# Key copies that start on the high parts and take the low parts last

## The chip, the cores and the metric

One core of a Trainium2 chip runs the whole program. The metric is the device time of one execution in microseconds (us). Its engines are called as in the profile: PE (TensorE), ACT (ScalarE), DVE (VectorE), POOL (GpSimd), SP (SyncE, which here issues nearly all DMA transfers).

## The reference

Two transformer layers over a batch of B = 32 items with T = 56 query rows of width C = 128 and 16 heads, and a context of J = 1500 rows per item. What matters here is the cross-attention of each layer, which reads the context of every item:

```python
xs = _layernorm(src, ln2_g, ln2_b)                 # layer 0 only; layer 1 takes the context as it is
k2, v2 = (_heads(t) for t in jnp.split(xs @ ed_wkv, 2, axis=-1))
q2 = _heads(xq @ ed_wq)
wei2 = jax.nn.softmax(jnp.einsum('bhtd,bhjd->bhtj', q2, k2) * scale, axis=-1)
ed_out = _merge(jnp.einsum('bhtj,bhjd->bhtd', wei2, v2)) @ ed_wproj + ed_bproj
```

Layer 1 does the same with other weights, a bias on queries, keys and values, and a layer norm behind it.

## The kernel before

Cross-attention runs item by item, 32 items in layer 0 and 32 in layer 1 (`cross_attention`, called twice). Each engine has its own program for an item, written by hand in a fixed order (`tensor_step`, `scalar_step`, `vector_step`, `gpsimd_step`, `sync_step`), and the engines meet at semaphores. Work for up to three items is in flight: while item b is scored, the keys of item b+1 are finished and copied, those of item b+2 are begun, and the context of a later item is loaded.

The way of a key block of item q, in the order in which it happens:

- `load` (L155) brings the context of an item from DRAM into c_raw, 125 partitions of 12 rows each, 750 KB in one DMA. In layer 0 it is issued first in `sync_step`, behind a wait on `normed`. In layer 1 it is issued last, by `load_after_transposes`, behind a wait for PE's transposes (`transposed`).
- PE transposes the context (L1089) and projects it in three pieces of 500 columns (L1103, `project_keys`). ACT writes each piece as a rounded high part k_hi (L1057, `high_keys`, semaphore `k_hi_done`), and DVE writes what the rounding lost as k_lo (L999, `low_keys`, `k_lo_done`). Pieces 0 and 1 come late in the step of item q-2, piece 2 at the start of the step of item q-1.
- SP copies them in `copy_keys` (L937) with 12 DMAs of 187.5 KB each, SBUF to SBUF, into k_op[u], the operand of the score matmuls: rows 0 to 31 hold the high part, 32 to 63 the low part, 64 to 95 the high part again, each for the four head groups g. All 12 count up one semaphore, `copied`.
- SP then issues 12 small copies of the queries of the next item but one (L947), and the load.

Who waits for `copied`: `high_keys` and `low_keys` for piece 0 of the next item but one, since they overwrite k_hi and k_lo (both exist once, k_op twice), and `score` of the item's first tile. On ACT, `high_keys` of piece 0 stands between the exponentials (L1041) of tiles 10 and 11, and the scores of the next item (L1146) wait for the score slot that the exponential of tile 11 frees.

```python
    def high_keys(act, q, a, first):
        act.wait_ge(m["k_projected"], 3 * q + a + 1)
        if a == 0 and not first:
            act.wait_ge(m["copied"], CPY * q)
    ...
    def load_after_transposes(sp, q, u):
        sp.wait_ge(m["transposed"], 2 * (q - 1))
        load(sp, q, u)
```

Of the kernel before, what the change touches and what calls it, by code (L numbers as in the profile page):

```python
# [862 lines left out]
def cross_attention(nc, s, own, ps, ctx, layer, c0, t):  # L863
# [11 lines left out]
    ctxT, k_hi, k_lo, k_op, v_op = t["ctxT"], t["k_hi"], t["k_lo"], t["k_op"], t["v_op"]  # L875
# [3 lines left out]
    m = c0["m"]  # L879
# [34 lines left out]
    def slot(b, k):  # L914

        return PROLOGUE_SLOTS + ITEM_SLOTS * b + k
# [12 lines left out]

    def copy_keys(sp, q, u, first):  # L930
        sp.wait_ge(m["k_hi_done"], 3 * (q + 1))
        sp.wait_ge(m["k_lo_done"], 3 * (q + 1))
        if not first:
            sp.wait_ge(m["slot_read"], slot(q - 2, TILE_SLOT[NT - 1]) + 1)
        for part, src in enumerate((k_hi, k_lo, k_hi)):
            for g in range(G):
                sp.dma_start(k_op[u][32 * part:32 * part + 32, g, :].bitcast(F32),  # L937
                             src[32 * g:32 * g + 32, :].bitcast(F32)).then_inc(m["copied"], 16)
# [355 lines left out]
    def sync_step(sp, b, u, first, kind, more):  # L1294
        if layer == 0 and more:
            sp.wait_ge(m["normed"], b + 2)
            load(sp, b + 3, 1 - u)
        if kind != "last":
            copy_keys(sp, b + 1, 1 - u, first)
        if kind == "full":  # L1300
            copy_queries(sp, b + 2, u, False)
# [15 lines left out]
    with nc.Block() as block:  # L1317
        @block.sync
        def _(sp):
            copy_queries(sp, FIRST, 0, layer == 0)  # L1320
            if layer == 0:
                sp.wait_ge(m["transposed"], 2)
                load(sp, 2, 0)
                copy_keys(sp, 0, 0, True)
            copy_queries(sp, FIRST + 1, 1, layer == 0)
            if layer == 1:
                load_after_transposes(sp, FIRST + 2, 0)
                load_after_transposes(sp, FIRST + 3, 1)
            for b in range(FIRST, LOOPED.start):
                sync_step(sp, b, b % 2, b == 0, "full", True)  # L1330
                if layer == 1:
                    load_after_transposes(sp, b + 4, b % 2)
            with sp.Fori(LOOPED.start, LOOPED.stop, 2) as b:
                for u in range(2):
                    sync_step(sp, b + u, u, False, "full", True)
                    if layer == 1:
                        load_after_transposes(sp, b + u + 4, u)
            for b in range(LOOPED.stop, LAST + 1):
                sync_step(sp, b, b % 2, False, kind_of(b), b + 3 <= LAST)
                if layer == 1 and b + 4 <= LAST:  # L1340
                    load_after_transposes(sp, b + 4, b % 2)
                if layer == 0 and b >= LAST - 2 and b < LAST:
                    sp.wait_ge(m["normed"], b + 2)
                    load(sp, b + 3, 1 - b % 2)
# [392 lines left out]
```

## Time and profile before

| | |
|---|---|
| median of 3 runs | 1818.72 us (1818.62 to 1823.92) |
| profiled execution, its own time | 1829.41 us |
| its span, first to last instruction | 1826.9 us |
| mean granted clock of TensorE | 0.970 |
| PE / DVE / ACT / POOL busy | 92% / 72% / 62% / 34% of the span |
| DMA moved | 206.97 MB, mean 113 GB/s |

The cross-attention of layer 0 lies between 265 and 984 us of the span and that of layer 1 between 1047 and 1780 us, roughly. The busy shares are averages over all stages. What an item costs is read from the distance between the same instruction of two neighbouring items, and what a wait costs from how late the next item then starts. "SPq" in a row is an issue by SyncE: it tells when a DMA is issued, not when it lands.

### The profile page before, as it was taken

To read this page: it belongs to the slowest core of one execution; us is meant where nothing else is said; L and a number is where in the kernel's file an instruction comes from. 1 tells how busy PE (TensorE), PEld (TensorE's weight loads), DVE (VectorE), ACT (ScalarE), POOL (GpSimd) and SP (SyncE) were. 2 spreads that over 40 slices of the span, in tenths; PEclk is the share of its full clock that TensorE was granted. 3 is DMA by queue.
4 is the path that set the end of the run, shared out by engine and by line. 5 is a ranking of instruction groups with operands and counts; after the bars stand their busy time and mean duration, and the time that the engine had idled before them with its cause. 6 is when DMAs were issued, how large, how long until landed. Compare 5 with 4: busy or idle time off the path is not lost. (4 is left out here: it accounts for less than half of the span.)

```text
span 1826.9 us, 56971 instructions
## 1 busy us (share of the span) xinstructions
PE 1688.2 (92%) x20868; PEld 1354.7 (74%) x20868; DVE 1323.1 (72%) x3011; ACT 1125.2 (62%) x1483; POOL 624.8 (34%) x575
## 2 busy tenths in 40 slices
PE   4688869999999999999999889999999999999994
PEld 4544548778888888888887568888888888888873
DVE  3566558878888888888884657777777777777746
ACT  2256556666666666666666356666666666666651
POOL 1367545445555555555440301111111111111103
PEclk9889979999999999999999799999999999999988
DMA  3000046565555555566655066666666666666620
GB/s 93 1 0 0 1 103 141 123 132 138 138 138 138 138 138 139 137 138 140 137 124 131 17 144 135 139 138 138 139 135 137 139 137 138 138 138 140 133 54 21
DMA packets 92242, 206.97 MB, mean 113 GB/s; under 512 B 53533, under 2 KB 59453, under 8 KB 92157
## 3 DMA queue, kind: packets, MB, share of 16 engines
q1 hardware_dynamic: 90188, 204.85, 50.8%
q10 hardware_dynamic: 1968, 0.96, 0.2%
q8 instruction: 56, 0.92, 0.2%
q14 instruction: 30, 0.24, 0.0%
HBM read 51.83 MB, written 0.92 MB: 29 GB/s over the span
## 5 line engine op out<-in xcount | busy, mean ns | idle before, releaser
L1008 DVE TENSOR_REDUCE c_part_max<-ps 128x1 f32<-128x500 f32 x1344 | 829.2, 672 | 246.5 <-PE ps L1122 237.0
L1041 ACT ACTIVATE c_probs<-ps 125x896 f32<-125x896 f32 x768 | 701.8, 918 | 210.7 <-PE ps L1146 132.0
L1146 PEld LDWEIGHTS ps<-c_q_op,c_k_op 103*125 103x125 f32 x3072 | 429.6, 189 | 154.4 <-issue 65.2
L1122 PE MATMUL ps<-c_k_hi,c_q_blk 128*128 128x500 f32 x1344 | 506.7, 450 | 9.0 <-POOL c_q_blk L955 4.0
L1146 PE MATMUL ps<-c_q_op,c_k_op 103*125 103x224 f32 x3072 | 482.7, 286 | 27.5 <-ACT c_probs L1041 16.2
L965 POOL TENSOR_TENSOR c_q_op<-c_q_parts,quad_mask 96x224 fp32r<-96x224 f32 x256 | 135.1, 556 | 886.2 <-DMA c_q_parts<-oT_all 614.9
L1162 PE MATMUL ps<-c_probs,c_v_op 125*32 125x168 f32 (+1 forms) x12288 | 324.0, 262 | 0.0
L1162 PEld LDWEIGHTS ps<-c_probs,c_v_op 125*32 125x32 f32 x12288 | 284.3, 110 | 43.3 <-ACT c_probs L1041 14.9
L1122 PEld LDWEIGHTS ps<-c_k_hi,c_q_blk 128*128 128x128 f32 x1344 | 229.0, 193 | 84.0 <-DVE c_part_max L1008 55.8
L1103 PE MATMUL ps<-c_ctxT,wk 128*128 128x500 f32 x384 | 199.2, 603 | 3.5 <-ACT c_ctxT L1048 3.5
L1134 PE MATMUL ps<-wv,c_ctxT 128*125 128x128 f32 x1536 | 193.9, 276 | 0.7 <-ACT c_probs L1041 0.6
L1134 PEld LDWEIGHTS ps<-wv,c_ctxT 128*125 128x125 f32 x1536 | 182.5, 187 | 11.4 <-ACT c_probs L1041 1.1
L1071 ACT ACTIVATE c_v_op<-ps 125x1024 f32<-125x1024 f32 (+1 forms) x128 | 104.6, 818 | 102.7 <-PE ps L1134 102.7
L1048 ACT ACTIVATE c_ctxT<-ps 128x1000 f32<-128x1000 f32 x64 | 64.5, 1007 | 155.5 <-PE ps L1089 155.5
L955 POOL TENSOR_TENSOR c_q_blk<-q_hi,head_mask 128x896 fp32r<-128x896 f32 x64 | 107.9, 1686 | 3.5 <-POOLq L129 3.5
L999 DVE SCALAR_TENSOR_TENSOR c_k_lo<-ps,cols,c_k_hi 128x500 fp32r<-128x500 f32 x96 | 70.9, 739 | 48.1 <-ACT c_k_hi L1057 46.8
L182 POOL TENSOR_TENSOR c_rstd<-c_ve,minus_half 125x12 f32<-125x12 f32 x32 | 72.6, 2269 | 64.9 <-DVE c_ve L175 64.8
L979 POOL TENSOR_TENSOR c_xhat<-c_raw,c_mv 125x1536 f32<-125x1536 f32 x31 | 85.7, 2763 | 4.3
L983 POOL TENSOR_TENSOR c_xhat<-c_xhat,c_rstd 125x1536 f32<-125x1536 f32 x31 | 85.4, 2755 | 2.4
L1057 ACT ACTIVATE c_k_hi<-ps,cols 128x500 fp32r<-128x500 f32 x96 | 65.6, 683 | 32.6 <-PE ps L1103 21.0
L1023 DVE TENSOR_TENSOR c_q_op<-ps,ident 7x896 fp32r<-7x896 f32 x64 | 69.3, 1083 | 21.4 <-PE ps L1128 18.2
L163 DVE BATCH_NORM_STATS2 c_stats<-c_raw 125x6 f32<-125x128 f32 x384 | 82.4, 280 | 0.0
(139 smaller groups left out, 1346.8 us busy)
## 6 DMA issues: line engine op xcount, KB each, us to landing
c_k_op<-c_k_hi SPq DMA_DIRECT2D x512, 187.5 KB, 5.5
c_raw<-in_ctx_dram SPq DMA_DIRECT2D x64, 750.0 KB
c_k_op<-c_k_lo SPq DMA_DIRECT2D x256, 187.5 KB, 5.8
c_q_parts<-q_hi SPq DMA_DIRECT2D x512, 7.0 KB, 4.2
c_q_parts<-oT_all SPq DMA_DIRECT2D x256, 7.0 KB, 3.0
x_all<-in_x_dram SPq DMA_DIRECT2D x1, 896.0 KB, 4.7
out_dram<-p_yb SPq DMA_DIRECT2D x8, 112.0 KB, 1.9
w<-in_L_xattn_ff_w_dram ACTq DMA_DIRECT2D x1, 256.0 KB, 7.0
```

Of the source, the lines that this page charges most:

```text
L955: nc.gpsimd.tensor_tensor(q_blk[u][:, :, :], qT.unsqueeze(1).to_broadcast([C, H, T]), s["head_mask"][:, :].unsqueeze(2).to_broadcast([C, H ...
L965: nc.gpsimd.tensor_tensor(q_op[u][0:96, g, :, :], parts.unsqueeze(1).to_broadcast([96, GH, T]), s["quad_mask"][0:96, :].unsqueeze(2).to_br ...
L979: nc.gpsimd.tensor_tensor(xhat[u][:, :, :], raw[u][:, :, :], mv[u][:, :, 0:1].to_broadcast([JP, NT, C]), ALU.subtract).then_inc(m["centred ...
L983: nc.gpsimd.tensor_tensor(xhat[u][:, :, :], xhat[u][:, :, :], rstd[u][:, :].unsqueeze(2).to_broadcast([JP, NT, C]), ALU.mult).then_inc(m[" ...
L1008: nc.vector.tensor_reduce(part_max[:, i // 3, i % 3:i % 3 + 1], ps[:, 4 + i % 3, 0:JB], AX.X, ALU.max).then_inc(m["max_done"], 1)
L1041: nc.scalar.activation(probs[(NT * u + n) % NB][:, :].rearrange("p (a n) -> p a n", a=2), ps[0:JP, 2 * k:2 * k + 2, 0:2 * GT], ACT.Exp).th ...
L1071: nc.scalar.activation(v_op[u][:, 8 * part:8 * part + tiles, 0:H * VH].rearrange("p n (h e) -> p n h e", e=VH)[:, :, :, 0:D], ps[0:JP, 2 * ...
L1103: nc.tensor.matmul(ps[:, 4 + a, 0:JB], weights(q)[0][:, :], ctxT[:, JB * a:JB * a + JB], start=True, stop=True).then_inc(m["k_projected"], 1)
L1122: nc.tensor.matmul(ps[:, 4 + a, 0:JB], rows, k_hi[:, JB * a:JB * a + JB], start=True, stop=True).then_inc(m["max_scored"], 1)
L1134: mm = nc.tensor.matmul(ps[0:JP, 2 * k + n // 4 - 2 * part, C * (n % 4):C * (n % 4) + C], ctxT[:, JP * n:JP * n + JP], weights(q)[1][:, :] ...
L1146: mm = nc.tensor.matmul(ps[0:JP, 2 * k + g // 2, GT * (g % 2):GT * (g % 2) + GT], k_op[u][:, g, JP * n:JP * n + JP], q_op[u][:, g, :, :].r ...
L1162: mm = nc.tensor.matmul(ps[32 * g:32 * g + 32, 7, c0:c1], v_op[u][:, n, GH * VH * g + v0:GH * VH * g + v0 + 32], probs[(NT * u + n) % NB][ ...
```

## The change

`copy_keys` waits for the high parts alone before its first copies, issues the eight copies of the high part first (rows 0 to 31, then rows 64 to 95 of k_op), and waits for the low parts only in front of the last four (rows 32 to 63). Sources, destinations, sizes and the number of DMAs stay as they are. A line is added to the function, so that the lines behind it have numbers that are higher by one.

```diff
     def copy_keys(sp, q, u, first):
         sp.wait_ge(m["k_hi_done"], 3 * (q + 1))
-        sp.wait_ge(m["k_lo_done"], 3 * (q + 1))
         if not first:
             sp.wait_ge(m["slot_read"], slot(q - 2, TILE_SLOT[NT - 1]) + 1)
-        for part, src in enumerate((k_hi, k_lo, k_hi)):
+        for part, src in ((0, k_hi), (2, k_hi), (1, k_lo)):
+            if part == 1:
+                sp.wait_ge(m["k_lo_done"], 3 * (q + 1))
             for g in range(G):
                 sp.dma_start(k_op[u][32 * part:32 * part + 32, g, :].bitcast(F32),
                              src[32 * g:32 * g + 32, :].bitcast(F32)).then_inc(m["copied"], 16)
```

SP's queue before, at one item of the loop of layer 1, from the load behind one item's query copies to the query copies of the next. c_raw is the context, c_k_op the operand of the scores; a row's count is that of equal DMAs in a row.

```order
L155 ISA [waits c0_transposed]
L155 DMA c_raw<-in_ctx_dram 125x1536
L931 REGISTER_ALU
L934 ISA [waits c0_k_lo_done,c0_k_hi_done]
L937 DMA c_k_op<-c_k_hi 32x1500 [waits c0_slot_read]
L937 DMA c_k_op<-c_k_hi 32x1500 x3
L937 DMA c_k_op<-c_k_lo 32x1500 x4
L937 DMA c_k_op<-c_k_hi 32x1500 x4
L943 REGISTER_ALU
L947 ISA [waits c0_q_op_done]
```

The same place of SP's queue in the changed kernel:

```order
L155 ISA [waits c0_transposed]
L155 DMA c_raw<-in_ctx_dram 125x1536
L931 REGISTER_ALU
L933 ISA [waits c0_k_hi_done]
L938 DMA c_k_op<-c_k_hi 32x1500 [waits c0_slot_read]
L938 DMA c_k_op<-c_k_hi 32x1500 x7
L938 DMA c_k_op<-c_k_lo 32x1500 [waits c0_k_lo_done]
L938 DMA c_k_op<-c_k_lo 32x1500 x3
L944 REGISTER_ALU
L948 ISA [waits c0_q_op_done]
```

The wait on k_lo_done has moved behind eight copies, and the four copies of the low part have moved behind the last four of the high part. The load ahead of them, its wait on the transposes, and the query copies behind them stand where they stood. The programs of PE, DVE, ACT and POOL are the same but for line numbers.

## Rows read from the trace of the kernel before

**Rows 1.** The page: the span, and PE's busy time.

```profile
span 1826.9 us, 56971 instructions
PE 1688.2 (92%) x20868; PEld 1354.7 (74%) x20868; DVE 1323.1 (72%) x3011; ACT 1125.2 (62%) x1483; POOL 624.8 (34%) x575
```

**Rows 2.** Waits of SP's queue: us in total, times, longest us.

```profile
SPq L932 <- DVE c_k_lo L999: 230.5, 50, 9.8
...
SPq L155 <- PE ps L1089: 48.1, 27, 2.4
```

**Rows 3.** ACT's waits for key copies: whole span, then 1185 to 1742 us.

```profile
ACT c_k_hi L1057 <- DMA c_k_op<-c_k_hi: 19.4, 11, 7.8
...
ACT c_k_hi L1057 <- DMA c_k_op<-c_k_hi: 2.6, 7, 1.2
```

**Rows 4.** Timeline of an ordinary item of layer 1: start, length, instruction.

```profile
1582.69 0.27 SPq L155 DMA_DIRECT2D c_raw<-in_ctx_dram  x1
1586.75 3.51 SPq L937 DMA_DIRECT2D c_k_op<-c_k_hi  x4
...
1585.12 0.67 ACT L1057 ACTIVATE c_k_hi<-ps,cols 128x500 fp32r<-128x500 f32 x1
...
1604.48 0.68 ACT L1057 ACTIVATE c_k_hi<-ps,cols 128x500 fp32r<-128x500 f32 x1
...
1585.82 0.74 DVE L999 SCALAR_TENSOR_TENSOR c_k_lo<-ps,cols,c_k_hi 128x500 fp32r<-128x500 f32 x1 [0.88 <-ACT c_k_hi L1057]
```

**Rows 5.** Stretches of it: busy us by engine, clock, DMA share, GB/s.

```profile
1585.00:1587.00 2.00, 2.00 (x48) 1.78 (x50) 1.18 (x2) 1.99 (x4) 2.00 (x3) 1.00 0.32 132
1588.00:1592.00 4.00, 4.00 (x54) 3.59 (x47) 2.44 (x4) 1.81 (x2) 0.00 (x0) 1.00 1.00 213
```

**Rows 6.** Its last two key copies: first and last issue, and issue to landing.

```profile
L937 SPq DMA_DIRECT2D c_k_op<-c_k_hi x2: 590/592/595, 1594.5 to 1595.2; - x2
...
DMA to landing us min/median/max: 7.1/8.1/9.1
```

**Rows 7.** Timeline of an ordinary item of layer 0.

```profile
816.63 0.53 SPq L947 DMA_DIRECT2D c_q_parts<-oT_all  x1
817.80 0.27 SPq L155 DMA_DIRECT2D c_raw<-in_ctx_dram  x1
823.73 2.52 SPq L937 DMA_DIRECT2D c_k_op<-c_k_hi  x4
...
841.36 0.68 ACT L1057 ACTIVATE c_k_hi<-ps,kv_bias 128x500 fp32r<-128x500 f32 x1
```

**Rows 8.** Its last two key copies, as rows 6.

```profile
L937 SPq DMA_DIRECT2D c_k_op<-c_k_hi x2: 599/676/752, 830.4 to 831.1; - x2
...
DMA to landing us min/median/max: 6.3/6.4/6.4
```

**Rows 9.** Timeline of the longest such wait between 1185 and 1742 us.

```profile
1284.55 0.27 SPq L155 DMA_DIRECT2D c_raw<-in_ctx_dram  x1
1288.60 2.76 SPq L937 DMA_DIRECT2D c_k_op<-c_k_hi  x4
...
1307.37 0.27 SPq L155 DMA_DIRECT2D c_raw<-in_ctx_dram  x1
1312.38 2.52 SPq L937 DMA_DIRECT2D c_k_op<-c_k_hi  x4
...
1307.52 0.68 ACT L1057 ACTIVATE c_k_hi<-ps,cols 128x500 fp32r<-128x500 f32 x1 [1.20 <-DMA c_k_op<-c_k_hi]
...
1309.06 0.59 PE L1146 MATMUL ps<-c_q_op,c_k_op 103*125 103x224 f32 x3 [1.04 <-ACT c_probs L1041]
```

**Rows 10.** Timeline of an early item of layer 0 with a wait.

```profile
359.77 0.27 SPq L155 DMA_DIRECT2D c_raw<-in_ctx_dram  x1
362.98 1.17 SPq L937 DMA_DIRECT2D c_k_op<-c_k_hi  x2
...
383.34 0.68 ACT L1057 ACTIVATE c_k_hi<-ps,kv_bias 128x500 fp32r<-128x500 f32 x1 [2.76 <-DMA c_k_op<-c_k_hi]
```

## The prediction

> **What bounds the kernel now.** I began with the page. PE is busy for 1688.2 us of a span of 1826.9 us, 92% [rows 1]. So a change to SP's queue, which computes nothing, can only pay or cost where PE waits for what SP started. Next I read who waits for the key copies. ACT does, at the high part of the next keys: 19.4 us in 11 waits over the whole span, of which only 2.6 us in 7 waits lie between 1185 and 1742 us, in the steady part of layer 1 [rows 3]. Four waits with 16.8 us are left for the starts of the two layers. What SP waits for is much more, 230.5 us in 50 waits for the low part [rows 2], and that is the number that invites the change. But it is idle time of SP, and counts only if the last copy lands earlier and somebody waits for that landing.
>
> So I followed one item of each layer from issue to landing. In layer 0 the load is issued at 817.80 and the first key copy at 823.73 [rows 7]. The last copy is issued at 831.1 and lands 6.4 us later, at 837.5 [rows 8]. ACT wants to overwrite k_hi at 841.36 and does so without idle time [rows 7]: 3.9 us of slack. In layer 1 the load goes out at 1582.69, the first copy at 1586.75, and the high part of the next keys starts at 1604.48, again without idle time [rows 4]. The last copy, issued at 1595.2, lands after 9.1 us at 1604.3 [rows 6]. The slack is 0.2 us.
>
> Why does the same set of 12 copies take 837.5 - 823.73 = 13.8 us in layer 0 and 1604.3 - 1586.75 = 17.6 us in layer 1? Before the copies reach the DMA engines, their busy share is 0.32 at 132 GB/s [rows 5]: the load alone keeps some five of the 16 engines full. Once the copies are there, the share is 1.00 but the rate only 213 GB/s [rows 5]. Layer 0 has 5.93 us between load and first copy [rows 7], layer 1 has 4.06 us [rows 4]. So in layer 1 more of the load is still under way when the copies come, and those five engines must finish the load and then their part of each of the copies. **The last landing follows the load, and comes later the more of the load runs beside copies.** From load issue to last landing I get:
>
> - 19.7 us where the copies follow by 5.93 us [rows 7, 8],
> - 21.6 us where they follow by 4.06 us [rows 4, 6],
> - 23.0 us where they follow by 4.05 us (1307.52 - 1284.55, an item that ACT waited for) [rows 9],
> - 23.6 us where they follow by 3.21 us (383.34 - 359.77, ACT waited) [rows 10].
>
> Against the load, an earlier start of the copies goes with a later end, not an earlier one.
>
> The Trainium skill, "DMA: Bandwidth & Descriptors", section "Why a DMA increments its semaphore by 16 and not by 1", says that a DMA issued by SP runs on the largest number of engines up to 16 that divides its outer dimension, which for 125 partitions is 5. By that rule the share of a lone load should be 5/16 = 0.31; the trace's 0.32 agrees.
>
> **The change, step by step.**
>
> *The wait that goes.* In layer 1 the third high part ends at 1585.12 + 0.67 = 1585.79 and the third low part at 1585.82 + 0.74 = 1586.56 [rows 4]. The copies can be issued 0.77 us earlier. The same lag stands in every item of layer 1, and it is a little longer in layer 0.
>
> *The wait that comes.* It stands in front of the ninth copy, behind eight issues. Four copies take 2.5 to 3.5 us to issue [rows 4, 7], so the ninth is due at least 5 us after the first and the low part is ready after 0.77 us. The wait ends before it begins: nothing. If it did not, four copies, 12 query copies and the load would be queued behind it.
>
> *What else moves.* All 12 copies and the 12 query copies behind them start about 0.8 us earlier. POOL uses the query copies an item later. The load is the point. In layer 0 the last query copy ends at 816.63 + 0.53 = 817.16 and the load follows at 817.80 [rows 7], so SP's own work sets the load, and load and copies move together. Their distance stays 5.93 us, and the 3.9 us of slack hide it all. Without this slack it would be a gain of up to 0.8 us an item. In layer 1 the load waits for PE's transposes: 27 waits with 48.1 us [rows 2], so there it stays where it is. The distance shrinks from 4.06 to 3.29 us.
>
> *The price.* From the two ordinary items, 21.6 - 19.7 = 1.9 us of landing for 5.93 - 4.06 = 1.87 us of distance, 1.02 us per us. So 0.77 us costs 0.78 us of landing. Bounds: nothing, if a further overlap cost nothing, and from the item with 3.21 us, (23.6 - 21.6) / (4.06 - 3.21) = 2.35 us per us, hence 1.8 us. I take 1.02, since it comes from ordinary items of the steady parts; the early item may suffer from other things at the start.
>
> *The slack.* A wait of 1.20 us on ACT made the next item's scores wait 1.04 us where 0.16 is usual, so 0.88 us late; some 0.3 us are absorbed [rows 9]. An ordinary item then has 0.2 + 0.3 = 0.5 us, while seven of the some 24 items in the stretch (557 us at 22.8 us) already wait [rows 3] and have less than 0.3. I take 0.25 us for the mean, an estimate. Then 0.78 - 0.25 = 0.53 us are left over.
>
> *Where it goes next.* A late item partly cures the one behind it. In rows 9 the load went out at 1307.37, 22.82 us behind the previous one as if nothing had happened, since the transposes precede the stall, but the copies only at 1312.38, 5.01 us later. The distance has grown by 0.96 us, and the load is early against the new start. With a stall of 0.53 us the next landing comes 0.53 + 0.54 = 1.07 us earlier against need, and there is no stall; then it begins again. I count every second item: 27 x 0.53 / 2 = 7.2 us.
>
> *The starts.* Four waits of 16.8 us. Where the load is set by PE the landing comes 0.8 later, where SP sets it, 0.8 earlier; I cannot tell each from the rows, and take +0.8 us in sum, between -3.1 (4 x 0.77) and +3.1.
>
> Sum: +8.0 us. The profiled execution took 1829.4 us and has 2.5 us around its span; the median of the runs is 10.7 us lower. I put the sum on the median, 1818.7 + 8.0 = 1826.7 us. The 10.7 us may mean that ordinary runs have more slack here than the profiled one.
>
> **The rivals.**
>
> *B, the early start pays.* If the last landing followed the first copy, all waits would shrink by up to 0.77 us. Of 19.4 us in 11 waits, the five of over 0.6 us (the four at the starts, and 1.20) would give at most 0.77 each, 3.9 us, and the six small ones together the 1.4 us left of the 2.6. That is 5.3 us at most, 1813.4 us. For it: the 12 copies would be issued earlier, and for most engines that is an earlier end. Against it: the four distances above. It decides if the five loaded engines are not the last to finish. The Trainium skill, "DMA: Bandwidth & Descriptors", section "Rules for kernel authors", says to issue a DMA early and wait on its semaphore late; that rule speaks for this rival. The trace speaks against it in layer 1, where the load is in the way.
>
> *C, hidden.* The overlap costs less than 0.33 us per us, or ordinary runs have 0.6 us more slack: then nobody waits longer, and the starts cancel, 1818 to 1821 us. For it: the unprofiled runs are 10.7 us faster. Against it: seven items wait already.
>
> *D, worse.* The price is 2.35 us per us: 1.8 - 0.25 = 1.55 us every second item, 21 us, 1841 us with the starts. The early item speaks for it; rows 9, with 23.0 us at an ordinary distance, shows how much a landing scatters.
>
> **How the numbers follow.** The later landing as summed 0.45, C 0.33, B 0.12, D 0.10. Up to about 0.3% (5.5 us) a measurement here cannot tell from no change. B's full price is just at that bound, so faster gets 0.09. C, the weaker half of B and the weak end of the sum (a slope of 0.6 gives 0.21 / 2 x 27 = 3 us) give same 0.41; slower 0.50. The range reaches from most of B to most of D, 1815 to 1838 us. The likeliest case alone spans 1822 to 1832 us.
>
> **What the changed profile would show.** SP's first key copy 0.77 us earlier against the third high part; no wait of SP in front of the ninth. In layer 1 a distance of about 3.3 us between load and first copy, a landing some 22.4 us behind the load, and ACT's waits for copies between 1185 and 1742 us up from 2.6 us to about 10 (12 of 0.8 us, of which PE feels 0.5), in alternate items; in layer 0 no such wait. I am wrong if the distance shrinks and the landing does not come later (C), or if these waits get fewer (B).

## The result and the profile after

The changed kernel takes 1825.11 us (median of 20 runs, 1819.09 to 1829.47) against 1819.32 us for the kernel before in the same comparison (20 runs, 1815.87 to 1823.96). The ratio is 1.0028, 95% interval 1.0017 to 1.0039: slower by 0.3%, or 5 to 6 us.

The execution that the profile shows says it less plainly. First and last lines are the page's span and busy times of the changed kernel.

```profile
span 1824.6 us, 56921 instructions
...
PE 1682.2 (92%) x20868; PEld 1349.4 (74%) x20868; DVE 1321.2 (72%) x3011; ACT 1123.7 (62%) x1483; POOL 624.5 (34%) x575
```

Its span is 2.3 us shorter than the one in rows 1. That is because the profiled execution of the kernel before lost some 7.5 us in its first eight items: from the first to the ninth item's scores it took 189.9 us, and each of the 13 other profiles of this study, the changed kernel's among them, took 181.5 to 184.9 us. So I compare stretches. From the third to the thirty-first item of layer 1, 28 items, the first scores of these two items on PE start at these times, first before, then after (timeline of PE):

```profile
1102.16 0.36 PE L1146 MATMUL ps<-c_q_op,c_k_op 103*125 103x224 f32 x1 [0.15 <-issue]
1743.42 0.34 PE L1146 MATMUL ps<-c_q_op,c_k_op 103*125 103x224 f32 x1 [0.17 <-ACT c_ctxT L1051]
```

```profile
1096.23 0.36 PE L1147 MATMUL ps<-c_q_op,c_k_op 103*125 103x224 f32 x1 [0.15 <-issue]
1742.85 0.34 PE L1147 MATMUL ps<-c_q_op,c_k_op 103*125 103x224 f32 x1 [0.18 <-ACT c_ctxT L1052]
```

641.26 us have become 646.62: 5.4 us are lost in the steady part of layer 1. In layer 0, from the ninth to the last item, it is 525.3 before and 525.1 after.

The waits between 1185 and 1742 us of the changed kernel, ACT's and then SP's (us in total, times, longest), answer to rows 3 and rows 2.

```profile
ACT c_k_hi L1058 <- DMA c_k_op<-c_k_lo: 8.3, 12, 1.0
```

```profile
SPq L155 <- PE ps L1090: 66.4, 23, 3.4
SPq L933 <- ACT c_k_hi L1058: 55.7, 20, 3.2
```

ACT now waits 8.3 us for key copies where it waited 2.6 us. SP waits for the high parts instead of the low ones, and no row of it names the wait in front of the ninth copy. What it saved there it waits at the load, 66.4 us in 23 waits in this stretch alone, against 43.9 us in 23 waits in the same stretch before. That difference is no loss by itself: the load goes out when PE's transposes allow it, in both kernels.

Two neighbouring items show how it goes (timeline of SP, ACT and PE of the changed kernel); rows 4 and rows 9 are their counterparts.

```profile
1580.93 0.27 SPq L155 DMA_DIRECT2D c_raw<-in_ctx_dram  x1
1584.08 5.50 SPq L938 DMA_DIRECT2D c_k_op<-c_k_hi  x8
1589.62 2.50 SPq L938 DMA_DIRECT2D c_k_op<-c_k_lo  x4
...
1603.69 0.27 SPq L155 DMA_DIRECT2D c_raw<-in_ctx_dram  x1
1607.34 1.17 SPq L938 DMA_DIRECT2D c_k_op<-c_k_hi  x2
```

```profile
1583.28 0.68 ACT L1058 ACTIVATE c_k_hi<-ps,cols 128x500 fp32r<-128x500 f32 x1
...
1603.21 0.68 ACT L1058 ACTIVATE c_k_hi<-ps,cols 128x500 fp32r<-128x500 f32 x1 [0.58 <-DMA c_k_op<-c_k_lo]
...
1625.91 0.68 ACT L1058 ACTIVATE c_k_hi<-ps,cols 128x500 fp32r<-128x500 f32 x1
```

```profile
1581.65 0.36 PE L1147 MATMUL ps<-c_q_op,c_k_op 103*125 103x224 f32 x1 [0.16 <-issue]
1604.75 0.37 PE L1147 MATMUL ps<-c_q_op,c_k_op 103*125 103x224 f32 x1 [0.42 <-ACT c_probs L1042]
1627.77 0.36 PE L1147 MATMUL ps<-c_q_op,c_k_op 103*125 103x224 f32 x1 [0.15 <-issue]
```

The first copy follows the end of the third high part (1583.28 + 0.68 = 1583.96) by 0.12 us, and the load by 3.15 us instead of 4.06. The last copy, now one of the low part, lands 22.3 us behind the load (1603.2 - 1580.93). ACT stood idle for 0.58 us, and PE's next item is 23.10 us behind the last one. In the item that follows, the copies are 3.65 us behind the load, ACT does not wait, and then the pattern starts over: 12 waits in some 24 items. The item without a wait takes 23.02 us all the same, not 22.83. After a wait ACT is still behind in the next item, and the third high part there ends some 0.2 us late against PE's first scores.

Is it the load's five engines that finish last, as the prediction has it? The DMA share just before the last landing says so. First an ordinary item of the kernel before (landing at 1604.3), then the item above of the changed kernel (landing at 1603.2); columns as in rows 5:

```profile
1601.00:1603.00 2.00, 2.00 (x15) 1.69 (x14) 1.95 (x4) 1.38 (x2) 0.00 (x0) 1.00 0.34 69
```

```profile
1599.50:1601.50 2.00, 2.00 (x15) 1.70 (x14) 1.95 (x4) 1.72 (x2) 0.00 (x0) 1.00 0.34 75
```

The share has dropped from 1.00 to 0.34, about that of a lone load (0.32): the work of some five engines is left. That they are the load's five is not in these rows; the runs below that move or split the load bear it out.

### The profile page after: what moved, and what is told of

It is laid out like the page before. It is cut to its first block and busy times, and to the rows that moved or that the text cites. A ratio compares the mean times of both kernels' runs of the same rounds, so it can differ in the third digit from the quotient of the medians.

```text
span 1824.6 us, 56921 instructions
## 1 busy us (share of the span) xinstructions
PE 1682.2 (92%) x20868; PEld 1349.4 (74%) x20868; DVE 1321.2 (72%) x3011; ACT 1123.7 (62%) x1483; POOL 624.5 (34%) x575
```

## Experiments

All times below are medians with the ratio to the kernel before on the same chip. "28 items" is the stretch from the third to the thirty-first item of layer 1, as above; it is 641.3 us before and 646.6 us for the changed kernel.

**The order alone.** Both waits are put in front again, the order stays high, high, low.

```diff
         sp.wait_ge(m["k_hi_done"], 3 * (q + 1))
+        sp.wait_ge(m["k_lo_done"], 3 * (q + 1))
...
-            if part == 1:
-                sp.wait_ge(m["k_lo_done"], 3 * (q + 1))
```

(Against the changed kernel; `...` marks lines left out, here and below.)

> The new order of the copies (high, high, low) with both waits in front of the first copy, as before: the copies start when they did. Theory A (the copies start earlier against a load that does not move, more of the load runs beside them, and its engines finish later): nothing changes, within 2 us of the kernel before, ACT's waits for key copies in the steady part of layer 1 stay near 2.6 us. Rival O (it is the order: other rows of the operand are written while the load runs): 5 us slower, ACT's waits in alternate items as in the changed kernel.

1817.73 us, 0.9988 (0.9972 to 1.0004). The 28 items take 639.6 us, 1.7 us less than before, and ACT's waits for copies in the steady part almost vanish:

```profile
ACT c_k_hi L1057 <- DMA c_k_op<-c_k_lo: 0.2, 1, 0.2
```

The time is within the 2 us that I expected, but in the trace it is not nothing: the waits went from 2.6 to 0.2 us, and the mean landing from 21.9 to 21.6 us behind the load. The order is not the loss. In the steady part it helps; in the whole kernel a gain is not shown, since the interval includes 1.

**The early start alone.** Old order high, low, high, first four copies early.

```diff
-        for part, src in ((0, k_hi), (2, k_hi), (1, k_lo)):
+        for part, src in ((0, k_hi), (1, k_lo), (2, k_hi)):
```

> The early start without the new order: high, low, high, the first four copies wait for the high parts alone, and the wait for the low parts stands in front of the fifth. Theory A: as the changed kernel, 5 us slower than before, distance from load to first copy 3.1 us after a stall and 3.7 us after none, stalls in alternate items. Rival O (the order): within 2 us of before. Rival W (the wait in the middle of the copies costs): other than the changed kernel, since the wait stands 2.5 us behind the first copy instead of 5.

1838.16 us, 1.0106 (1.0084 to 1.0128): 19 us slower than before, where theory A had expected 5 and rival O no loss; both numbers missed. The 28 items take 653.4 us, 12.1 us more than before, and in the stretch of rows 3 ACT waits 14.5 us for copies instead of 2.6. One of its items (SP, then ACT), and the waits of that stretch:

```profile
1591.25 0.27 SPq L155 DMA_DIRECT2D c_raw<-in_ctx_dram  x1
1594.40 1.17 SPq L938 DMA_DIRECT2D c_k_op<-c_k_hi  x2
...
1614.24 0.68 ACT L1058 ACTIVATE c_k_hi<-ps,cols 128x500 fp32r<-128x500 f32 x1 [1.27 <-DMA c_k_op<-c_k_hi]
```

```profile
ACT c_k_hi L1058 <- DMA c_k_op<-c_k_hi: 14.5, 13, 1.7
```

At the same 3.15 us between load and first copy, the landing is 23.0 us behind the load, and 22.3 in the changed kernel. So the changed kernel is a large loss from the early start, with part of it given back by the order: 6.8 of 12.1 us over the 28 items. Theory A has the first, but knew nothing of the second. Two causes of the giving back remained: the order changes which rows of the operand are written behind one another, and from where they are read. Rival W, that the place of the wait for the low parts matters, also stood: here it is in front of the fifth copy, and in the changed kernel in front of the ninth.

**Destination or source.** The operand's rows are laid out high, high, low, and the query side to match. The copies read as in the changed kernel but write rows 0, 32 and 64 onwards in turn, as in the old order.

```diff
-        for part, src in ((0, k_hi), (2, k_hi), (1, k_lo)):
-            if part == 1:
+        for part, src in ((0, k_hi), (1, k_hi), (2, k_lo)):
+            if part == 2:
...
-        for part, src in enumerate((s["q_hi"], s["q_hi"], s["q_lo"])):
+        for part, src in ((0, s["q_hi"]), (2, s["q_hi"]), (1, s["q_lo"])):
...
```

> Changed kernel with the rows of the operand laid out high, high, low instead of high, low, high (the query side to match): the copies still start early and read high, high, low, but write rows 0 to 31, 32 to 63, 64 to 95 in turn, as in the early start with the old order. Theory P (what the new order gives back comes from the destination rows: rows 0 to 63 one behind the other are slow beside the load): as the early start with the old order, some 15 us or more slower than before, landings 22.9 us behind the load at a distance of 3.1 us. Rival S (it comes from the sources: k_hi read twice in a row, k_lo last): as the changed kernel, 5 us slower than before, landings 22.4 us behind the load.

1844.27 us, 1.0120 (1.0090 to 1.0151). The 28 items take 662.9 us. An item with the same distance as the two above:

```profile
1593.18 0.27 SPq L155 DMA_DIRECT2D c_raw<-in_ctx_dram  x1
1596.32 1.17 SPq L938 DMA_DIRECT2D c_k_op<-c_k_hi  x2
...
1616.70 0.68 ACT L1058 ACTIVATE c_k_hi<-ps,cols 128x500 fp32r<-128x500 f32 x1 [1.82 <-DMA c_k_op<-c_k_lo]
```

23.5 us behind the load, the worst of the three. With the sources of the changed kernel and the destinations of the old order it is at least as slow as the early start in the old order, so what the new order gives back comes from the destinations. Rival S falls, and so does W, since the wait stands in front of the ninth copy here too. The 28 items take 9.5 us more than with the old order early; this run also changes the rows and the order of the query copies, and what these 9.5 us come from was not tested.

**Alternating destinations.** The eight high copies go to rows 0 to 31 and rows 64 to 95 in turn, group by group.

```diff
-        for part, src in ((0, k_hi), (2, k_hi), (1, k_lo)):
-            if part == 1:
+        for part, src, g in [(p, k_hi, g) for g in range(G) for p in (0, 2)] + [(1, k_lo, g) for g in range(G)]:
+            if part == 1 and g == 0:
...
-            for g in range(G):
+            if True:
```

> Changed kernel with the eight high copies alternating between rows 0 to 31 and rows 64 to 95, group by group; the low ones last. Theory P (destination rows): landings come earlier than in the changed kernel, at most 22 us behind the load at a distance of 3.1 us, and the time is no slower than before, 1815 to 1820 us. Rival S (sources): as the changed kernel, 5 us slower than before.

1814.41 us, 0.9963 (0.9946 to 0.9981), 0.4% faster than the kernel before. The 28 items take 639.4 us and none waits, which is 1.9 us of the gain and no more than the order alone gave. At the start of layer 1 ACT's long wait is 5.3 us, where it was 7.8 before and 10.4 in the changed kernel. The same distance once more, and this time ACT has no idle time in front of the high part:

```profile
1567.35 0.27 SPq L155 DMA_DIRECT2D c_raw<-in_ctx_dram  x1
1570.50 5.81 SPq L938 DMA_DIRECT2D c_k_op<-c_k_hi  x8
...
1589.08 0.68 ACT L1058 ACTIVATE c_k_hi<-ps,cols 128x500 fp32r<-128x500 f32 x1
```

The landing is at most 21.7 us behind the load; the trace has no landing times for this kernel, so the start of the high part is the bound. DMA rates in the 6 us that begin 3.2 to 3.5 us behind the first copy, changed kernel and then this one (us, busy by engine, clock, DMA share, GB/s):

```profile
1587.30:1593.30 6.00, 6.00 (x44) 5.31 (x43) 4.87 (x9) 4.31 (x5) 0.00 (x0) 1.00 1.03 189
```

```profile
1574.00:1580.00 6.00, 6.00 (x46) 5.35 (x45) 5.14 (x9) 4.46 (x5) 0.00 (x0) 1.00 1.02 212
```

With all 16 engines busy in both, alternating moves 212 GB/s and the changed kernel 189. The Trainium skill, "SBUF — State Buffer", section "Door 1: The DMA port swizzle", says that partitions 0 to 63 share one half of the 16 DMA ports and 64 to 127 the other. The four orders of destinations agree with it. The same page, in the section "Can I just issue two DMAs to hit both halves?", says of two DMAs on different halves that they gain only 6% over a single one; here alternating instead of four and four gave 12% in this window. One thing changed beside the destinations: the groups are read in the order 0, 0, 1, 1 and so on instead of 0 to 3 twice, and no run separates the two.

**The load spread over more engines.** Each context load becomes two DMAs, of 112 and of 13 partitions (the waits for it count to twice the value, not shown in the cut). With the old waits of the kernel before, and with the change.

```diff
-    sp.dma_start(raw[:, :, :].rearrange("p n d -> p (n d)").unsqueeze(1),
-                 ctx.rearrange("b (p n) d -> p b (n d)", p=JP)[:, bass.ds(q, 1), :]).then_inc(loaded, 16)
+    for p0, p1 in ((0, 112), (112, JP)):
+        sp.dma_start(raw[p0:p1, :, :].rearrange("p n d -> p (n d)").unsqueeze(1),
+                     ctx.rearrange("b (p n) d -> p b (n d)", p=JP)[p0:p1, bass.ds(q, 1), :]).then_inc(loaded, 16)
```

> Kernel before, with each context load issued as two DMAs, partitions 0 to 111 and 112 to 124, so that it spreads over more engines than five. Theory A: no group of engines is left behind, the last key copy lands some 2 to 4 us earlier in layer 1 (less than 20 us behind the load), ACT's waits for copies in the steady part vanish, 3 to 6 us faster. Rival (the landing is set by all bytes in flight, not by the engines that hold the load): landings stay where they are, within 2 us of before.

> Changed kernel with the load split as in the other run. Theory A: the early start has nothing to collide with, so it costs nothing against the split load with the old waits, the two are within 2 us of each other and both 3 to 6 us faster than before. Rival (the early start costs by itself): 5 us slower than the split load with the old waits.

1803.90 us, 0.9921 (0.9899 to 0.9943), with the old waits, and 1804.68 us, 0.9921 (0.9900 to 0.9942), with the change. The 28 items take 639.4 and 639.3 us. The early start costs nothing once the load is spread. The gain is about three times what I expected: only 2 us of it are in the steady part, and some 10 us lie between the first and the third item of layer 1, which take 45.2 us instead of 54.7. The wait of 7.8 us in rows 3 stood there, behind two loads at once, and is gone. The split load in layer 1 with the old waits (SP and ACT; the last two copies; the DMA share with the load alone, and just before the last landing):

```profile
1561.84 0.83 SPq L156 DMA_DIRECT2D c_raw<-in_ctx_dram  x2
1565.89 2.48 SPq L938 DMA_DIRECT2D c_k_op<-c_k_hi  x4
...
1583.65 0.68 ACT L1058 ACTIVATE c_k_hi<-ps,cols 128x500 fp32r<-128x500 f32 x1
```

```profile
L938 SPq DMA_DIRECT2D c_k_op<-c_k_hi x2: 590/592/594, 1572.8 to 1573.4; - x2
...
DMA to landing us min/median/max: 5.3/5.4/5.4
```

```profile
1562.00:1565.00 3.00, 2.84 (x16) 1.87 (x15) 1.91 (x4) 2.86 (x6) 3.00 (x4) 1.00 0.79 219
...
1575.50:1577.50 2.00, 2.00 (x40) 1.55 (x43) 2.00 (x5) 0.97 (x2) 0.00 (x0) 1.00 1.02 201
```

The last copy lands at 1578.8, 12.9 us behind the first copy and 17.0 behind the load, where rows 4 and 6 have 17.6 and 21.6. The load alone fills 0.79 of the engines and moves 219 GB/s (this stretch begins with the issue's latency), against 0.32 and 132 in rows 5. Until shortly before the last landing all engines work now (1.02, where it was 0.34). The bytes in flight are the same, so the rival that they set the landing is out. And here the early start does what it was meant to do: the mean landing of the eighth to the twenty-ninth item goes from 17.1 us behind the load to 16.3. Nobody waits for it, so it gains nothing.

**The load split and the copies alternating.**

> The alternating copies with the context load split into partitions 0 to 111 and 112 to 124. Theory A: layer 1 has no wait for copies left, so nothing is gained over the split load alone: 0.992 of before, within 2 us of the split load with the old copies. If the copies' own rate matters at the starts, up to 3 us faster than that.

1804.56 us, 0.9902 (0.9874 to 0.9929). The intervals of the three kernels with a split load overlap; a further gain is not shown.

**The copies later still, in layer 1.**

```diff
         sp.wait_ge(m["k_lo_done"], 3 * (q + 1))
+        if layer == 1:
+            sp.wait_ge(m["max_done"], NM * q + 1)
```

> Kernel before, but in layer 1 the key copies also wait for the first maximum of the item, some 0.7 us later still. Theory A: the distance from load to first copy grows from 4.06 to some 4.7 us, the last copy lands about 0.5 us or more earlier against the load, ACT's waits for copies in the steady part fall from 2.6 us to under 1, and the kernel is 1 to 3 us faster by starting its copies later. Rival B (the last landing follows the first copy): 0.7 us more wait in most items of layer 1, up to 10 us slower.

1822.08 us, 1.0007 (0.9992 to 1.0022). ACT's waits for copies are gone from the steady part, and the 28 items take 639.6 us, 1.7 us less than before. The mean landing is 21.3 us behind the load instead of 21.9, 0.6 us earlier for a start 0.5 us later: in the trace a later start is the better one, and rival B, with up to 10 us of loss, is out. One distance between load and first copy, 4.57 us:

```profile
1575.00 0.27 SPq L155 DMA_DIRECT2D c_raw<-in_ctx_dram  x1
1579.57 2.63 SPq L939 DMA_DIRECT2D c_k_op<-c_k_hi  x4
```

The whole kernel did not get measurably faster, against the 1 to 3 us that I expected. From the first to the third item of layer 1 it took 1.4 us more than before, a difference of the size by which profiles scatter there; a gain of 1.7 us, 0.1%, is in any case under what the comparison resolves.

**The load behind the copies, in layer 1.** `load_after_transposes` is called behind `copy_keys` of the next item instead of behind `copy_queries`, with the old waits and with the change.

```diff
             copy_keys(sp, b + 1, 1 - u, first)
+        if layer == 1 and (not isinstance(b, int) or FIRST < b <= LAST - 3):
+            load_after_transposes(sp, b + 3, 1 - u)
...
```

The cut leaves out the three calls behind the steps that this one replaces.

> Kernel before, but in layer 1 each context load is issued behind the 12 key copies of the next item instead of in front of them (the two loads at the start of the layer stay). Theory A: the last key copy lands some 13 us behind the first as in layer 0, 4 us of slack in every item, no wait of ACT for copies in the steady part, and part of the 7.8 us wait at the start goes too: 3 to 8 us faster. Rival: the load then lands late for DVE or PE, or the query copies behind it for POOL: slower.

> Changed kernel with the load of layer 1 behind the key copies. Theory A: the early start has no load to collide with, so it costs nothing: within 2 us of the kernel before with the load behind. Rival (the early start costs by itself): 5 us slower than that.

1820.24 us, 0.9995 (0.9979 to 1.0011), and 1819.59 us, 0.9990 (0.9976 to 1.0004). No wait for copies in the steady part, 28 items in 639.4 and 639.2 us. With no load in front of them, copies that start early cost nothing. I expected 3 to 8 us of gain; the steady part gives 1.9 us, and the start of the layer, with its two loads in front, is no better than it was (54.2 and 57.7 us for two items, against 54.7).

**The change in one layer only.** The wait for the low parts is in front in the other layer; the order is new in both.

> The change in layer 0 alone; layer 1 waits for both parts and then copies in the new order. Theory A: in layer 0 SP's own work sets the load, load and copies move together, and 3.9 us of slack hide the landing: within 2 us of before, or faster by up to 2 us by the start of layer 0. Rival (the loss is not that of layer 1): 3 us slower or more.

1816.82 us, 0.9981 (0.9964 to 0.9997). No loss in layer 0. Since the order alone has 0.9988, a gain of layer 0 by itself is not shown.

> The change in layer 1 alone; layer 0 waits for both parts and copies in the new order. Theory A: the loss lies in the steady part of layer 1, 5 to 8 us slower than before, 641.3 us becomes 646 to 647 us over the 28 items from 34 to 62. Rival (half the loss lies in layer 0): 3 us slower or less.

1827.72 us, 1.0030 (1.0015 to 1.0046), 649.1 us for the 28 items. The loss of the change, 1.0028, is all there with layer 1 alone.

## Why the prediction was right, and where it was off

The time (1825.1 us, 1826.7 predicted) and the place (the steady part of layer 1, alternate items, in layer 0 nothing) came out as forecast. The step itself was 5 to 6 us instead of the 8.0 of the sum. C is out, since the loss is clear of the interval and sits in new waits, and D, with 21 us, is far off. By its steps:

- **The wait that goes and the wait that comes.** The copies follow the third high part by 0.12 us, 0.84 us earlier than in rows 4 where I had 0.77, and no wait for the low parts shows. Right.
- **What moves with it.** Layer 0 kept its pace; in layer 1 the load stayed with PE's transposes, and the distance fell from 4.06 to 3.15 us in the items that waited. Right, and shown: with the load behind the copies or spread over more engines, the early start costs nothing.
- **The engines that finish last.** Right, and shown: the DMA share of 0.34 before the last landing, and 1.02 with the load spread.
- **The price.** This step was mis-sized, by two errors of opposite sign. I priced 1.02 us of landing per us of distance and let the order change nothing. With the old order, the mean landing is 21.9 us behind the load at 4.05 us (19 items of the kernel before) and 23.0 us at 3.14 us (11 items of the early start alone), 1.2 us per us. The new order takes 0.6 us off at the short distance (22.4 us, 12 items of the changed kernel) and 0.3 us at the long one. Together the landing moved from 21.9 to 22.4 us, 0.5 us instead of the 0.78 of the sum. I had read the order as a matter of when the low parts are ready, and never asked where each copy writes. That I still named 22.4 us was luck: I started from one item with 21.6 us, 0.3 us under the mean.
- **The slack.** I took 0.25 us for the mean. But 10 of the 19 items at 4.05 us waited already, so that their landing had no slack; this makes up for the smaller move of the landing. Of each wait some 0.3 us are absorbed, as said, but not for good: the item behind a wait takes 23.02 us instead of 22.83. That term was missing, 12 x 0.19 = 2.3 us.
- **Every second item.** 12 waits of 8.3 us between 1185 and 1742 us; I had expected 12 of about 10 us. The steady part lost 5.4 us, not 7.2: 12 times 0.45 us in a pair of items, where I had 13.5 times 0.53.
- **The starts.** +0.8 us predicted. At the start of layer 1 ACT's wait grew from 7.8 to 10.4 us, +2.6 us; the scores of the very first item start at 262.9 us, against 264.7 with the order alone. Their scatter between executions is as large as these differences, so the sum stays open.
- **The 10.7 us between profile and median.** I took them for more slack in ordinary runs. Most of it was the 7.5 us that the one profiled execution lost in its first eight items.

Rival B does not hold in layer 1: copies that start some 0.5 us later against the load took the waits away. It holds once the load is spread, where an earlier start lands earlier and nobody waits. In layer 0 a gain from it is not shown.

What is not settled is why the order of the destinations matters. The DMA packets of the eighth to the twenty-ninth item of layer 1 show only where it acts. While the load was under way, a copy packet of 6000 bytes took 0.52 us on average with the early start and rows 0, 32 and 64 onwards in turn, 0.49 in the changed kernel and 0.45 alternating. Behind the load's last packet it was 0.454, 0.445 and 0.410 us. So the first order costs mainly beside a load, while alternating helps with and without one. That ports are the reason rests on the page's rule and on four orders that agree with it.

## What to carry to other kernels

A DMA that starts earlier can end later, if it runs into one that uses few engines, as the copies did here: look at the last landing against every transfer in flight, not at the issuing queue's idle time. The sign of it is a DMA share that drops to the share of the lone transfer before the last landing. Such a load is worth splitting first: here 112 and 13 partitions instead of 125 brought 0.8%, more than any timing or order of the copies. And where several copies write different partitions, try letting neighbours in the queue go to different halves; here that brought 0.4%.

## What was not expected of the hardware

- Destinations matter: at the same 3.15 us of distance from the load, landings were 23.0 to 23.5 us behind the load with rows 0 to 63 written one behind the other, 22.3 us with rows 0 to 31, 64 to 95, 32 to 63, and at most 21.7 us with the first eight alternating.
- The engines' busy share did not give the rate: 1.03 at 189 GB/s and 1.02 at 212 GB/s for the same copies beside the same load.
- A 750 KB load of 125 partitions kept 0.32 of the engines busy at 132 GB/s; cut into 112 and 13 partitions, 0.79 at 219 GB/s.
